# Adjacency units in three raw buffers loaded by halves, with seven converted halves each for high and low parts

## The edit

`raw` has three slots instead of four; `a_high` and `a_low` have seven halves instead of six. Every unit is loaded by two transfers of 128 x 1024 (512 KB) with a semaphore for each half. Where the old unit in the slot was multiplied, each half's transfer waits for the low part of that half alone; where it was summed, both wait for the whole sum. ScalarE waits for each half before it reads it; VectorE's whole-unit sums and folds wait for both halves.

```diff
--- before.py
+++ after.py
@@ -16,8 +16,8 @@
 BANK = 512
 CH = GC // BANK
 CB = BANK // P
-RAW = 4
-HIGH, LOW = 6, 6
+RAW = 3
+HIGH, LOW = 7, 7
 EPS = 1e-5
 
 
@@ -430,7 +430,7 @@
         rows_in = sem("rows_in")
         consts = sem("consts")
         rounded = sem("rounded")
-        landed = [sem(f"landed{i}") for i in range(RAW + HELD)]
+        landed = [[sem(f"landed{i}_{jb}") for jb in range(JB)] for i in range(RAW + HELD)]
         act_half = sem("act_half")
         dve_half = sem("dve_half")
         pe_high = sem("pe_high")
@@ -545,16 +545,15 @@
                 else:
                     source = a_rows[g * NU + j * VU + k]
                 old = last_use_before(unit)
-                if old is not None:
-                    if LOADS[old][3]:
-                        sp.wait_ge(dve_half, JB * (SPLIT_NO[old] + 1))
-                    elif LOADS[old][4] == SUMS_ON["S"]:
+                for jb in range(JB):
+                    if old is not None and LOADS[old][3]:
+                        sp.wait_ge(dve_half, JB * SPLIT_NO[old] + jb + 1)
+                    elif old is not None and LOADS[old][4] == SUMS_ON["S"]:
                         sp.wait_ge(act_summed, same_kind_before(old) + 1)
-                    else:
+                    elif old is not None:
                         sp.wait_ge(dve_summed, same_kind_before(old) + 1)
-                if SLOT[unit] >= RAW:
-                    assert unit < SWEEP
-                sp.dma_start(landed_in(unit), source).then_inc(landed[SLOT[unit]], 16)
+                    mine = bass.ts(jb, GC)
+                    sp.dma_start(landed_in(unit)[:, mine], source[:, mine]).then_inc(landed[SLOT[unit]][jb], 16)
                 if n in X_AFTER:
                     i = X_AFTER.index(n)
                     sp.dma_start(group(x, i), group(x_in, i)).then_inc(x_loaded[i], 16)
@@ -713,17 +712,17 @@
                     continue
                 g, j, k, products, sums = LOADS[unit]
                 if not products:
-                    act.wait_ge(landed[SLOT[unit]], 16 * landings(unit))
                     for jb in range(JB):
+                        act.wait_ge(landed[SLOT[unit]][jb], 16 * landings(unit))
                         b = g * GB + k * JB + jb
                         half = landed_in(unit)[:, bass.ts(jb, GC)]
                         last = nc.scalar.activation(half, half, ACT.Copy, accum_out=rpart[:, b, j:j + 1])
                     last.then_inc(act_summed, 1)
                     continue
                 s = SPLIT_NO[unit]
-                act.wait_ge(landed[SLOT[unit]], 16 * landings(unit))
                 for jb in range(JB):
                     h = JB * s + jb
+                    act.wait_ge(landed[SLOT[unit]][jb], 16 * landings(unit))
                     wait(act, pe_high, h - HIGH + 1)
                     wait(act, dve_half, h - HIGH + 1)
                     target, source = a_high[:, h % HIGH, :], landed_in(unit)[:, bass.ts(jb, GC)]
@@ -1027,7 +1026,9 @@
                 if sums == SUMS_ON["S"]:
                     continue
                 new = landed_in(unit)
-                dve.wait_ge(landed[SLOT[unit]], 16 * landings(unit))
+                for jb in range(JB):
+                    if not products or jb == 0:
+                        dve.wait_ge(landed[SLOT[unit]][jb], 16 * landings(unit))
                 if products:
                     s = SPLIT_NO[unit]
                     for jb in range(JB):
```

## What the kernel has to compute

```python
h = relu(layernorm(x));  A = adj + I;  d = A.sum(1) ** -0.5
x = x + (d[:, None] * A * d[None, :]) @ h @ W0.T + b0                  # L0
h = relu(layernorm(x))
x = x + gru(relu(adj @ h @ Wmsg.T + bmsg), h)                          # L1
h = relu(layernorm(x))
x = x + (adj / rowsum(adj)) @ h @ Win + (adj.T / colsum(adj)) @ h @ Wout   # L2, L2T
h = relu(layernorm(x));  B = alpha * adj + (1 - alpha) * I on the diagonal
x = x + relu((B / rowsum(B)) @ h @ W3.T + b3)                          # L3
```

## Baseline

| what | value |
|---|---|
| time, median of 3 runs | 1102.04 us (1099.02 to 1105.59) |
| the profiled execution: its time, its span | 1100.88 us, 1099.1 us |
| busy: PE, PEld, DVE, ACT | 1033.9, 833.6, 838.4, 703.1 us |
| moved by DMA | 320.47 MB in 44993 packets, mean 292 GB/s |
| mean granted clock of TensorE | 0.992 |

### Profiler output for the unedited kernel

One profiled execution on the slowest core, in us unless ns is written; L12 is line 12 of the kernel. 1 busy time (PEld: TensorE's weight loads), 2 busy tenths in 40 slices (PEclk: granted clock), 3 DMA queues, 4 the chain that ended last, 5 costly groups with the idle time before them and its releaser, 6 DMA issues.

```text
span 1099.1 us, 13089 instructions
## 1 busy us (share of the span) xinstructions
PE 1033.9 (94%) x4592; PEld 833.6 (76%) x4592; DVE 838.4 (76%) x1101; ACT 703.1 (64%) x1026; POOL 58.6 (5%) x46
## 2 busy tenths in 40 slices
PE   1499999889999999999999999999999999999996
PEld 1378887678888777777777788788888888888885
DVE  6678896899474979844779888959738874489996
ACT  2787587745443766844558777858638873487863
POOL 0111121000000000000000000000000000000000
PEclk9999999999999999999999999999999999999999
DMA  9999999667544697644557899969858995499984
GB/s 383 422 422 419 422 411 366 252 261 267 188 170 179 253 359 268 253 137 163 213 181 279 301 375 383 337 234 335 332 191 329 339 365 180 164 354 343 371 299 163
DMA packets 44993, 320.47 MB, mean 292 GB/s; under 512 B 5120, under 2 KB 5376, under 8 KB 6528
## 3 DMA queue, kind: packets, MB, share of 16 engines
q1 hardware_dynamic: 44928, 319.64, 76.1%
HBM read 317.53 MB, written 2.10 MB: 291 GB/s over the span
## 4 chain that ended last, share of the span: by engine, by line
PE 60%; DVE 2%; issue 2%; ACT 1%; POOL 0%; ACTq 0%; DVEq 0%
PE acc L1197 35%; PE acc L1223 17%; PE E L1100 2%; PE acc L1163 1%; PE E L1123 1%; PE E L1120 1%; ACT a_high L734 1%; DVE a_low L1037 1%; PE acc L1178 1%; PE E L1086 1%; PE E L1127 1%; PE E L1126 1%; PE E L1110 0%; ACT work L611 0%; PE E L1133 0%
## 5 line engine op out<-in xcount | busy, mean ns | idle before, releaser
L1037 DVE TENSOR_TENSOR a_low<-raw,a_high 128x1024 fp32r<-128x1024 f32 x500 | 583.6, 1220 | 167.7 <-PE acc L1223 84.3
L734 ACT CAST a_high<-raw 128x1024 fp32r<-128x1024 f32 x372 | 370.9, 1054 | 141.0 <-DMA raw<-a_rows 65.9
L1197 PE MATMUL acc<-a_high,h_high 128*128 128x512 f32 x1236 | 393.7, 400 | 26.9 <-DVE h_low L916 24.0
L1197 PE MATMUL acc<-a_high,h_low 128*128 128x512 f32 x1236 | 386.0, 394 | 0.0
L1223 PE MATMUL acc<-a_low,h_high 128*128 128x512 f32 x1232 | 328.1, 391 | 4.9 <-DVE a_low L1037 4.9
L1197 PEld LDWEIGHTS acc<-a_high,h_high 128*128 128x128 f32 x1236 | 231.0, 190 | 81.6 <-DVE h_low L916 25.0
L1223 PEld LDWEIGHTS acc<-a_low,h_high 128*128 128x128 f32 x1232 | 231.3, 188 | 57.5 <-DVE a_low L1037 9.0
L1197 PEld LDWEIGHTS acc<-a_high,h_low 128*128 128x128 f32 x1236 | 234.7, 190 | 50.4
L732 ACT ACTIVATE a_high<-raw 128x1024 fp32r<-128x1024 f32 x128 | 134.4, 1054 | 55.8 <-issue 38.9
L584 POOL TENSOR_TENSOR rstd<-veps,mhalf 128x8 f32<-128x8 f32 x12 | 29.1, 2421 | 772.4 <-DVE veps L761 772.4
L720 ACT ACTIVATE raw<-raw 128x1024 f32<-128x1024 f32 x30 | 31.4, 1051 | 13.4 <-DMA raw<-a_cols 13.4
(11 more groups left out here) (112 smaller groups left out, 581.5 us busy)
## 6 DMA issues: line engine op xcount, KB each, us to landing
raw<-a_rows SPq DMA_DIRECT2D x186, 1024.0 KB, 5.6
raw<-a_cols SPq DMA_DIRECT2D x89, 1024.0 KB, 6.2
held<-a_rows SPq DMA_DIRECT2D x14, 1024.0 KB, 13.2
held<-a_cols SPq DMA_DIRECT2D x11, 1024.0 KB, 12.7
x<-x_in SPq DMA_DIRECT2D x4, 512.0 KB, 12.5
out<-x SPq DMA_DIRECT2D x4, 512.0 KB, 7.8
par<-params SPq DMA_DIRECT2D x1, 707.5 KB, 14.5
brow<-rows SPq DMA_DIRECT2D x2, 64.0 KB, 12.4
```

The source lines that it names most:

```text
L734: nc.scalar.copy(target, source).then_inc(act_half, 1)
L1037: nc.vector.tensor_tensor(a_low[:, h % LOW, :], new[:, bass.ts(jb, GC)], a_high[:, h % HIGH, :].bitcast(F32), ALU.subtract).then_inc(dve_h ...
L1197: last = nc.tensor.matmul(acc[:, r.bank, bass.ts(c, BANK)], part[:, b, :], a_high[:, (JB * s + jb) % HIGH, bass.ts(c, BANK)], start=unit = ...
```

## Forecast, written ahead of the run

The prediction took TensorE to bound the kernel behind the sweep, and transfers feeding the row sums to hold it up in the sweep. It summed 1102.0 + 4 (sweep) - 1.5 (behind it) = 1104.5 us, range 1096 to 1113 us.

## On the chip

The kernel now needs 2.6% more time.

The change made the kernel slower: 1130.42 us median (1128.85 to 1132.9), against 1102.33 us for the kernel before timed beside it. The ratio is 1.0258, with a 95% interval of 1.024 to 1.0277. The forecast was 1104.5 us, in a range of 1096 to 1113 us.

A forecast was written before the change was run, and what follows sets the result against it.

The forecast's parts named there:

- TensorE sets the time behind the sweep: Behind the sweep TensorE was taken as the limit: busy 98.81 of 100 us from 600 to 700 us.
- Three slots with halves come out even: Behind the sweep, a slot's turn of 8.1 us instead of 10.8 was expected even, perhaps 1 to 2 us won.
- A half does not wait for the other half: Behind the sweep, a half's landing and two conversions no longer wait for the other half; part of the 1 to 2 us.
- The sweep: Three slots turn round in 7.5 us against 8.3 needed; gaps over some 15 units cost about 4 us.
- 6.2 us for a landing: In the sweep, a column unit's time from issue to landing, partly queueing, leaving about 3.8 us for being summed.
- My 4.5 us for a landing without the queue: In the sweep, estimated landing without queueing; with 3.8 us of holding 8.3 us, over 7.5: 0.8 us gap per three units.
- 1 to 2 us won by deeper rings and earlier halves: Behind the sweep, perhaps 1 to 2 us won of TensorE's 4.9 us of waits for a low part.
- The strongest way to the other side: Rival: most short TensorE idle behind the sweep removed, some 9 us, ending at 1095 us; faster by over 0.5% given 0.17.

## Review

### Why the prediction was wrong

The main cause of the 28 us is the fourth raw slot, missed in the passes behind the sweep. With three slots and nothing of the half transfers the kernel took 1131.7 us; with half transfers and four slots 1105.2 us; with half transfers and three slots behind the sweep alone 1129.3 us; with three in the sweep alone 1107.5 us. The kernel before took 1102.1 us. With half transfers and four slots, the matmuls behind the sweep took the same 833.9 us as in the kernel before, and ScalarE waited there 29.4 us for landings; with three slots behind the sweep alone they took 854.3 us and it waited 76.7 us.

**"TensorE sets the time behind the sweep" held only with four slots.** The engine was busy 98.8 of 100 us from 600 to 700 us, and I took that as a property of the stage. It was a property of the stage with the slack that four slots gave.

**"Three slots with halves come out even" is the step that failed.** It stood in the sum as 1.5 us won behind the sweep, and measured 24.2 us lost. I compared what a slot's turn would be, 10.8 us before and 8.1 us after, and never summed what a turn needs. (The rows give 2.6 us a unit and not 2.7, as 12 x 98.81 / 462 = 2.57, so the turns are rather 10.3 and 7.7 us.) The need can be estimated from the traces. With three slots and whole units, a unit lands 4.8 us after its issue, by these rows from 720 to 1000 us of that run:

```profile
raw<-a_rows SPq DMA_DIRECT2D x40, 1024.0 KB, 4.8
raw<-a_cols SPq DMA_DIRECT2D x32, 1024.0 KB, 4.8
```

ScalarE then rounds two halves at 1.05 us, and VectorE ends with its second half, 1.22 us: 4.8 + 2.1 + 1.2 = 8.1 us, all of the 8.1 us that there are, or more, and the queue of the in-order engines has to be added. The trace bears it out: from 600 to 720 us of that run the median unit was read by ScalarE 0.02 us after it had landed, and a slot went from issue to issue in 9.3 us (4.8 landing, 3.6 from the first rounding to the last low part), against 11.9 us with four slots. Four slots leave 2.7 us, less what a unit waits in the queue of the DMA. By this estimate, each piece of an epilogue that lies between (2.16 us of scaling, twice 1.7 us of normalising, 1.2 us of residual) is hidden by that or comes through; no run took single pieces out. It comes through only where units come fast: from 300 to 400 us, with less data asked for, 451 matmuls passed against 453; from 600 to 700 us 440 against 462.

**"A half does not wait for the other half" assumed that a half lands sooner.** It does not. From 720 to 1000 us, with three slots and halves, the medians are these:

```profile
raw<-a_rows SPq DMA_DIRECT2D x79, 512.0 KB, 5.4
raw<-a_cols SPq DMA_DIRECT2D x64, 512.0 KB, 5.9
```

A half's turn needs 5.4 to 5.9 + 1.05 + 1.22 = 7.7 to 8.2 us, the same 8.1 us. So what halving saved on the two engines went into the landing; this too is an estimate from medians. The changed kernel and the one with three whole slots differ by 1.3 us, with overlapping intervals.

The Trainium skill's page "DMA: Bandwidth & Descriptors", section "Anatomy of one DMA — SWDGE (gpsimd) path", fits a transfer issued by GpSimd by 2.0 us plus the bytes over 436 GB/s; an estimate by that fit is 3.2 us for 512 KB and 4.4 us for 1 MB. These transfers are issued by SyncE, and the rows above differ: 4.8 us for 1 MB and 5.4 to 5.9 us for 512 KB with a neighbour right behind it. The measurement decides.

**The sweep: right in kind, over-sized for the slots, with a term missing.** I had put 4 us there for the gaps between transfers. Three slots in the sweep alone cost 2.4 us more than four, and even that is hardly clear of noise (ratios 1.0033 to 1.0067 and 1.0008 to 1.0038); from 30 to 60 us they lowered the rate from 410 to 368 GB/s. The working leaned on 6.2 us for a landing, the median of the whole execution; of the kernel before's own loads, those of column units took 7.6 us from 30 to 60 us and 14.8 us from 120 to 150 us. My 4.5 us for a landing without the queue was near: 4.8 us with three whole slots behind the sweep. Missing was the rate: with half transfers, which come in packets of 4 KB, the stream runs at 409 GB/s where it had 419 to 422, with three slots or four. Padding that leaves one transfer for each unit but cuts it into packets of 4 KB cost 4.6 us (ratio 1.0038, 1.0024 to 1.0051), but in its profiled execution only 1.1 us of that up to the end of the sweep. The Trainium skill's page "DMA: Bandwidth & Descriptors", section "iDMA fabric — 4 AXI ports for 8 engines, asymmetric across TPBs", has a load stream of 1 MiB transfers with 4 KiB rows at 408.7 GB/s; the trace agrees, with 408 to 410.

**"1 to 2 us won by deeper rings and earlier halves": nothing was won.** The changed kernel took 1130.42 us with seven halves of each kind and 1129.98 us with six. A ring between ScalarE's rounding and TensorE did not help here, where what lacked was input to the rounding. The strongest way to the other side that I had named, 9 us of TensorE's idle time recovered, rested on the same error.

**The clock is a small part of it.** After the stop of 3.3 us that ends at 724 us in the changed kernel, the granted clock was 0.69 from 725 to 730 us, and 17 matmuls passed in these 5 us, where 23 pass at full clock (46 in 10 us): some 1.3 us. After a stop of 2.1 us at 796 us it fell once more (0.66 from 795 to 800 us). But with three slots behind the sweep alone, a stop of 3.2 us at the same point was followed by a clock of 1.00 and 24 matmuls in 5 us (725 to 730 us), and this profiled execution, 1126.2 us, was still 25.3 us longer than that of the kernel before, 1100.9 us, both at a mean granted clock of 0.992. So the 20 us and more behind the sweep come without the clock. TensorE stood still there for 28.3 us (854.3 - 826.0) against 16.3 us (833.9 - 817.6), and the rest shows as longer busy time of the same matmuls; the records do not say how that part splits up.

### What to carry to other kernels

Before a prefetch slot is given up, sum what one turn of a slot needs (landing, rounding and forming the low part, the wait in the in-order engines) and hold it against slots times the time of a unit, in the stage where units are shortest; what is left over is all the epilogue work that can be hidden. A full busy share of the engine at the end of the chain says nothing about how near its feeding is to the edge: look at what its feeder waits for, ring space or landings. Here halving a transfer did not halve its landing while another followed it at once, so halves were no replacement for a slot, and a longer ring behind the rounding was none either.

### What the runs showed of the hardware

- Loads of 512 KB issued in pairs landed no sooner than single loads of 1 MB: from 300 to 400 us 5.4 us against 5.1 us in the kernel before. In that stretch the 16 completion events of one load come a median of 1.6 us apart from first to last for halves, against 0.5 us for whole units. With one transfer for each unit in packets of 4 KB it was 0.6 us, so the spread goes with the two transfers and not with the packet size; more was not tried.
- A saturated stream of loads ran at 408 to 410 GB/s with rows of 4 KB for each partition (DMA share 1.03), and at 419 to 422 GB/s with 8 KB (1.01), so 4 KB is some 3% less. By the Trainium skill's page "DMA: Bandwidth & Descriptors", section "Why small descriptors are slow (HBM only)", each packet has some three cycles of overhead on top of one for each 32 bytes, which gives an estimate of 1.2% (262 against 259 cycles for 8 KB); the measured loss is larger.
- Cutting the packets in two inside one transfer cost as much as cutting the transfer (1106.7 and 1105.2 us, against 1102.1), though not in the same place: in the profiled executions the first lost 1.1 us up to the end of the sweep and 3.8 behind it, the second 6.4 and nothing.
- A stop of TensorE of 3.2 to 3.3 us at the same point of the program was followed by a granted clock of 0.69 over the next 5 us in one execution and of 1.00 in another.
